# Sheaf pass of a graph kernel: 32 of 52 message columns summed by source in PSUM by TensorE, all 52 gathers of a chunk by GpSimd

## What was changed

TensorE finds no rows any more. GpSimd gathers all 52 columns of a chunk, in a row, after it has issued the chunk's scatters; it scatters only 20 columns. The messages of the other 32 columns are multiplied by a one-hot of the high part of the source (14 values) on VectorE, and TensorE multiplies the result by a one-hot of the low part (7 slices of 128) and accumulates over the whole pass in four PSUM banks, a turn later than before. Each column takes 21 matmuls with 224 moving columns. `spin` and `add_alike` now share a bank, and TensorE waits for ScalarE's copies between them. At the end VectorE copies the banks out, and `finish_sheaf` adds them. ScalarE's steps move with those of TensorE.

```diff
-SPE = 36
+SPE = 32
 SJP = J - SPE
-SG = SPE // QC
-SN = 2 * SG
+SN = SPE // 2
 NQ13 = J // QC
-CUTS = (0, 12, 24, 36, J)
+CUT = SJP // 2
+CUTS = (0, CUT, SJP)
...
-        low = [s.sb(f"low{k}", [P, SPE * P], F16) for k in range(2)]
-        all_src = s.sb("allsrc", [P, J * P], I16)
-        same = [s.sb(f"same{k}", [P, J, P], BF16) for k in range(2)]
+        low = [s.sb(f"low{k}", [P, SPE]) for k in range(2)]
+        all_low = s.sb("alllow", [P, LOW], F16)
+        all_src = s.sb("allsrc", [P, SJP * P], I16)
+        same = [s.sb(f"same{k}", [P, SJP, P], BF16) for k in range(2)]
...
-        low_hot = [s.sb(f"lowhot{k}", [P, NLO, QC * P], BF16) for k in range(2)]
-        high_hot = [s.sb(f"highhot{k}", [P, SPE, NHI]) for k in range(2)]
-        picked = s.sb("picked", [P, 2, W, NHI])
+        low_hot = [s.sb(f"lowhot{k}", [P, 2, LOW], BF16) for k in range(2)]
+        high_hot = [s.sb(f"highhot{k}", [P, SPE, NHI], BF16) for k in range(2)]
+        laid = [s.sb(f"laid{k}", [P, 2, 3, NHI, FD], BF16) for k in range(2)]
...
-        found_ps = [s.ps(f"found{k}", [P, 2, 256]) for k in range(2)]
...
+        by_low = [s.ps(f"bylow{n}", [P, 2, 256]) for n in range(4)]
+        turn_ps, hidden_ps, v_ps = s.ps("turnp", [P, 512]), s.ps("hiddenp", [P, QC * P]), s.ps("vp", [P, 512])
+        added_ps = turn_ps[:, P:P + CUT * MW].rearrange("p (j w) -> p j w", w=MW)
...
                 def scatters(a, first=False, gathers=None):
                     i, k = a.turn, a.k
                     pool.wait_ge(placed[k], i + 1)
-                    if gathers is not None:
-                        ready_to_gather(gathers)
                     pool.sem_inc(g.gate, 1)
-                    for j in range(J):
+                    for j in range(SJP):
...
-                        if gathers is not None and j % 3 == 2 and j // 3 < SJP:
-                            gather(gathers, j // 3)
-                        if j == J // 2 and not (first and k == 0):
+                        if j == SJP // 2 and not (first and k == 0):
...
+                    if gathers is not None:
+                        ready_to_gather(gathers)
+                        for m in range(J):
+                            gather(gathers, m)
...
-                def build_low(a, q, fresh=False):
-                def take(o, a, n, fresh=False):
-                def fetch(o, a, n, first=False, last=False):
+                def lay(a, n, fresh=False):
+                    if not fresh:
+                        dve.wait_ge(put_down, a.c * SN + n - 1)
+                    if n == 0:
+                        dve.wait_ge(shortened, a.c * 3 + 3)
+                    for c in range(2):
+                        m = 2 * n + c
+                        dve.tensor_scalar(low_hot[n % 2][:, c, :], all_low[:, :], low[a.k][:, m:m + 1], None,
+                                          ALU.is_equal)
+                        last = dve.tensor_tensor(
+                            laid[n % 2][:, c, :, :, :],
+                            pieces[a.k][:, :, SJP + m, 0:FD].unsqueeze(2).to_broadcast([P, 3, NHI, FD]),
+                            high_hot[a.k][:, m, :].unsqueeze(1).unsqueeze(3).to_broadcast([P, 3, NHI, FD]), ALU.mult)
+                    last.then_inc(laid_out, 1)
...
                     for n in range(SN):
-                        if fetches:
-                            fetch(o, nxt, n, last=last)
+                        if n < SN - 1:
+                            if scatters:
+                                lay(older, n + 1, fresh=first and n == 0)
+                        elif reflects:
+                            lay(old, 0, fresh=isinstance(old.turn, int) and old.c == 0)
...
+                        if n == 0 and moves:
+                            begin(o, a)
...
-                        if reflects and n == 14:
+                        if reflects and n == 12:
                             find_places(o, old)
-                        if moves and n >= 9:
-                            compare(o, a, range((n - 9) * 6, min(J, (n - 8) * 6)))
-                        if moves and n >= 6:
-                            take_v(a, n - 6)
+                        if moves and 9 <= n <= 12:
+                            compare(o, a, range((n - 9) * 6, min(SJP, (n - 8) * 6)))
+                        if moves and n >= 4:
+                            take_v(a, n - 4)
                     if moves:
+                        prepare(o, a)
                         take_v(a, NQ13 - 1)
...
-                def find(a, n, first=False):
+                def put(a, n, cols, last=False):
+                    if cols.start == 0:
+                        pe.wait_ge(laid_out, a.c * SN + n + 1)
+                    for c in cols:
                         for part in range(3):
                             for k in range(NLO):
+                                done = pe.matmul(by_low[k // 2][:, k % 2, 0:NHI * FD],
+                                                 low_hot[n % 2][:, c, k * P:(k + 1) * P],
+                                                 laid[n % 2][:, c, part, :, :].rearrange("p h f -> p (h f)"),
+                                                 start=False, ...
+                    if cols.stop == 2:
+                        done.then_inc(put_down, 1)
...
+                def turn(a, scatters=True, reflects=True, moves=True, last=False):
+                    old, older = a.prev(), a.prev().prev()
                     for n in range(SN):
-                        if fetches:
-                            find(nxt, n)
-                        if moves and 3 <= n <= 15:
-                            spin(a, n - 3, first)
-                        if moves and 4 <= n <= 16:
-                            hide(a, n - 4, first)
-                        if moves and 5 <= n <= 17:
-                            unhide(a, n - 5, first)
-                        if reflects and 9 <= n <= 12:
-                            add_alike(old, n - 9, first=isinstance(old.turn, int) and old.c == 0)
+                        alike = reflects and 9 <= n <= 10
+                        if scatters:
+                            put(older, n, range(0, 1), last)
+                        if alike:
+                            if moves:
+                                pe.wait_ge(ends_copied, a.c * NQ13 + n - 1)
+                            add_alike(old, n - 9, first=isinstance(old.turn, int) and old.c == 0)
+                        if scatters:
+                            put(older, n, range(1, 2), last)
+                        if alike and moves:
+                            pe.wait_ge(added_out, old.c * 2 + n - 8)
+                        if moves and 1 <= n <= 13:
+                            spin(a, n - 1, isinstance(a.turn, int) and a.c == 0)
+                        if moves and 2 <= n <= 14:
+                            hide(a, n - 2, isinstance(a.turn, int) and a.c == 0)
+                        if moves and 3 <= n <= 15:
+                            unhide(a, n - 3, isinstance(a.turn, int) and a.c == 0)
...
 finish_sheaf:
+                o.link(dve.tensor_tensor(v, v, by_src[:, :, :], ALU.add))
```

More of the change, by code:

```diff
@@ L1953, in sheaf_pass @@
         all_in = s.sem("all_in")
-        index_in, low_in, high_in_s, edges_in, gathered, stored, placed = (
-            [s.sem(f"{n}{k}") for k in range(2)] for n in ("index_in", "low_in", "high_in", "edges_in", "gathered",
-                                                           "stored", "placed"))
+        index_in, edges_in, gathered, stored, placed = (
+            [s.sem(f"{n}{k}") for k in range(2)] for n in ("index_in", "edges_in", "gathered", "stored", "placed"))
         to_add_free = [s.sem(f"to_add_free{k}", 1) for k in range(2)]
@@ L1959, in sheaf_pass @@
         acc = by_edge(sums_d)
-        low_v, all_v = (t.rearrange("(c m) -> c m", m=J * P) for t in (g.low_d, g.src16_d))
-        per_table = J // NSUM
+        all_v = g.src16_d.rearrange("(c m) -> c m", m=J * P)
+        per_table = SJP // NSUM
         def line(view, c, lo, hi):
@@ L1973, in turn @@
                     if not fresh:
-                        sp.wait_ge(gathered[k], i * (16 * SJP))
+                        sp.wait_ge(gathered[k], i * (16 * J))
                     sp.dma_start(index[k][:, :], chunk(g.src_id, i, k)).then_inc(index_in[k], 16)
                     if not fresh:
[L1977 to L1983, removed]
+                        sp.wait_ge(prepared, c - 1)
                     for t, d in ((keep_in[k], g.keep_d), (src_in[k], g.src_fd)):
                         sp.dma_start(t[:, :], chunk(d, i, k)).then_inc(edges_in[k], 16)
+                    sp.dma_start(high_in[k][:, :], chunk(g.high_d, i, k)[:, SJP:]).then_inc(edges_in[k], 16)
                     sp.dma_start(dst_in[k][:, :, :], chunk(by_edge(expand), i, k)).then_inc(edges_in[k], 16)
@@ L2027, in scatters @@
                             pool.sem_inc(to_add_free[b.k], 1)
+                    if gathers is not None:
```

(166 more changed lines are left out.)

62 lines of the change are left out of this document (21 added, 41 removed).

## The program it belongs to

```python
xs, xd = x[src], x[dst]
F_s = householder(reflection(xs, xd)); F_d = householder(reflection(xd, xs))
L_sd = -einsum('eki,ekj->eij', F_s, F_d)
coef = deg_inv_sqrt[src] * deg_inv_sqrt[dst]
msg_s = coef[:, None] * einsum('eij,ej->ei', L_sd, xd)
msg_d = coef[:, None] * einsum('eji,ej->ei', L_sd, xs)
out = relu(x - zeros_like(x).at[src].add(msg_s) - zeros_like(x).at[dst].add(msg_d))
```

## Baseline

| | before |
|---|---|
| time, median of 3 runs | 26761.48 us (26747.24 to 26767.72) |
| the profiled execution | 26778.69 us, span 26776.9 us, mean granted TensorE clock 0.841 |
| TensorE matmul busy in the span | 18154.0 us (68%) |
| VectorE busy | 15657.9 us (58%) |
| ScalarE busy | 1451.2 us (5%) |
| GpSimd busy | 19162.4 us (72%) |
| first gather of the sheaf pass | 13908.3 us from the span's start |
| first and last scatter of the sheaf pass | 14209.0 and 21857.7 us |

### Profiler output for the unedited kernel

One profiled execution on the slowest core, in us unless ns is written; L12 is line 12 of the kernel. 1 busy time (PEld: TensorE's weight loads), 2 busy tenths in 40 slices (PEclk: granted clock), 3 DMA queues, 4 the chain that ended last, 5 costly groups with the idle time before them and its releaser, 6 DMA issues. The chain is left out here.

```text
span 26776.9 us, 418371 instructions
## 1 busy us (share of the span) xinstructions
PE 18154.0 (68%) x155012; PEld 14845.3 (55%) x155012; DVE 15657.9 (58%) x40197; ACT 1451.2 (5%) x3069; POOL 19162.4 (72%) x17828
## 2 busy tenths in 40 slices
PE   0789859999679995999939998898898922000000
PEld 0677744444368885877728888888888820000000
DVE  3688866666658885777736666666667624111111
ACT  0000000000000000000001111111111100000000
POOL 1777767777657775777746888888888863777776
PEclk9999969999879997999969999999999965555555
DMA  5222212222211111111112223223232234111111
GB/s 79 66 72 71 69 43 42 45 48 46 41 33 37 37 37 32 31 32 32 32 19 36 38 36 40 35 36 40 36 39 36 36 20 126 21 21 21 22 21 17
DMA packets 1707126, 1084.65 MB, mean 41 GB/s; under 512 B 1291531, under 2 KB 1565931, under 8 KB 1672139
## 3 DMA queue, kind: packets, MB, share of 16 engines
q0 software_dynamic: 934304, 199.11, 13.0%
q1 hardware_dynamic: 661867, 435.33, 6.9%
q10 hardware_dynamic: 110016, 437.07, 4.2%
HBM read 607.13 MB, written 462.62 MB: 40 GB/s over the span
## 5 line engine op out<-in xcount | busy, mean ns | idle before, releaser
L2018 POOL DMA_INDIRECT bysrc<-sheaf_e_toadd,sheaf_e_torow x3224 | 5193.4, 1611 | 1331.6 <-issue 762.5
L2257 PE MATMUL sheaf_e_found<-sheaf_e_parts,sheaf_e_lowhot 128*128 128x238 bf16 x46872 | 5288.7, 274 | 974.1 <-DVE sheaf_e_lowhot L2069 490.0
L867 PE MATMUL gat_e_found<-gat_e_parts,gat_e_lowhot 128*128 128x266 bf16 (+1 forms) x36456 | 5581.5, 315 | 413.1 <-DVE gat_e_rows L836 259.2
L940 POOL DMA_INDIRECT gat_e_rows<-att_t,gat_e_index x4712 | 4482.5, 951 | 1464.2 <-issue 1434.9
L2257 PEld LDWEIGHTS sheaf_e_found<-sheaf_e_parts,sheaf_e_lowhot 128*128 128x128 bf16 x46872 | 4697.3, 102 | 1412.2 <-issue 592.5
L690 POOL DMA_INDIRECT rgcn_e_rows<-rel_t,rgcn_e_index x4464 | 4232.4, 948 | 1491.4 <-issue 1356.7
L867 PEld LDWEIGHTS gat_e_found<-gat_e_parts,gat_e_lowhot 128*128 128x128 bf16 x36456 | 3592.0, 99 | 2402.1 <-DVE gat_e_rows L836 282.0
L1748 PEld LDWEIGHTS rgcn_e_found<-rgcn_e_parts,rgcn_e_lowhot 128*128 128x128 bf16 x41664 | 4075.1, 101 | 415.8 <-issue 328.7
L1748 PE MATMUL rgcn_e_found<-rgcn_e_parts,rgcn_e_lowhot 128*128 128x224 bf16 x41664 | 4274.3, 266 | 6.7 <-DVE rgcn_e_lowhot L1601 6.7
L690 POOL DMA_INDIRECT typed_e_rows<-typed_t,typed_e_index x3224 | 3049.4, 946 | 996.0 <-issue 982.5
L2609 DVE TENSOR_TENSOR typed_e_weightp<-typed_e_weight,typed_e_rows 128x52 f32<-128x52 f32 x62 | 16.9, 272 | 3539.8 <-DMA typed_e_rows<-typed_t,typed_e_index 3539.8
(11 more groups left out here) (457 smaller groups left out, 16759.4 us busy)
## 6 DMA issues: line engine op xcount, KB each, us to landing
sheaf_e_allsrc<-src_d ACTq DMA_DIRECT2D x62, 1664.0 KB
sumsatt<-gat_e_sums ACTq DMA_DIRECT2D x62, 1404.0 KB
gat_e_rows<-att_t,gat_e_index POOLq DMA_INDIRECT x4712
typed_t<-typed_p_y SPq DMA_DIRECT2D x98, 765.0 KB
rgcn_e_rows<-rel_t,rgcn_e_index POOLq DMA_INDIRECT x4464
sheaf_e_low<-low_d SPq DMA_DIRECT2D x62, 1152.0 KB
sumsatt<-gat_e_sums ACTq DMA_DIRECT2D x62, 1092.0 KB
rgcn_e_low<-low_d SPq DMA_DIRECT2D x124, 512.0 KB
```

The lines of the kernel that those rows point to most:

```text
L867: last = pe.matmul(self.found_ps[n % 2][:, c, 0:self.width * NHI], hot[:, k, col * P:(col + 1) * P], self.table.column(part, k), start=par ...
L940: pool.indirect_dma_start(rows_t[a.k][:, j, :], None, table, rows(index[a.k][:, j:j + 1]))\
L2018: pool.indirect_dma_start(g.by_src[k][r], rows(to_row[k][:, j:j + 1]), to_add[k][:, j, 0:FD], None, compute_op=ALU.add).then_inc(summed[k] ...
L2257: last = pe.matmul(found_ps[n % 2][:, c, 0:W * NHI], hot[:, k, col * P:(col + 1) * P], short.column(part, k), start=part == 0 and k == 0, ...
```

## Expected

GpSimd was taken to bound the pass before; after, stalls between VectorE and TensorE make a turn about 110 us. Sixty turns save 890 us, start and tail some 40 more, giving 25,830 us, range 25,550 to 26,150.

## Measured

The kernel now needs 3.3% less time.

| | before | after |
|---|---|---|
| time, median of 8 runs | 26763.99 us (26747.24 to 26773.55) | 25884.84 us (25874.3 to 25896.29) |
| ratio after to before, 95% interval | | 0.9672 (0.9661 to 0.9682) |
| span of the profiled execution | 26776.9 us | 25872.5 us |
| GpSimd busy in the steady 4000 us of the pass | 3235 us | 3222 us |
| TensorE matmul busy there | 3594 us | 3401 us |

A forecast was written before the change was run, and what follows sets the result against it.

The forecast's parts named there:

- GpSimd as the bound before: Steady sheaf pass before the change: GpSimd's scatters and gathers with their idle time fill 4001 of 4000 us.
- the saving from fewer scatters: GpSimd's queue in the sheaf pass: 20 scatters a turn instead of 52, 20 x 1.98 = 39.5 us.
- Its turn of about 110 us: Sheaf pass after the change: stalls make a turn about 110 us rather than GpSimd's 105, against 124.8 before.
- GpSimd's turn: Sheaf pass after: 20 scatters, 39.5 us, and 52 gathers at 0.946 + 0.31 us, 65.4 us, together 105 us.
- VectorE's new compare and product: VectorE in each turn: 32 compares of about 0.51 us and products of about 0.8 us add 42 us.
- TensorE was busy: TensorE in a turn: drops 85.6 us of matmuls, takes on 69 us, and is busy for about 93 us.
- the stalls: Turn's first half, two buffers: VectorE's steps of about 7 us outlast TensorE's 6.3, so TensorE stalls; turn about 110 us.
- Start and tail: Ends of the sheaf pass: added gathers and a TensorE turn nearly cancel dropped finding and scatters, some 40 us less.
- 60 x 14.8 = 888: Loop of the sheaf pass: sixty turns, each 14.8 us shorter, save 890 us as the prediction rounds it.
- The risk named: VectorE's new product or compare at half rate: over 125 us a turn, kernel about 26,850 us; slower given 0.03.

## Review

### Why the time was right, in part by luck, and which reasons were wrong

**The main cause of the gain.** GpSimd sets the pace of the sheaf pass before and after, and the change gives it less to issue. Before, 52 scatters of 1.977 us and 16 gathers of 1.376 us (with the idle time before each) filled its turn of 124.8 us. After, 20 scatters of 2.100 us and 52 gathers of 1.359 us fill 112.7. Scatters fell by 60.8 us a turn and gathers rose by 48.6. That is 704 us between the first scatter and the last gather. The prediction had GpSimd as the bound before, and the saving from fewer scatters. Its turn of about 110 us was near the measured 112.7, but for another reason than the true one: it gave GpSimd 105 us and the loop of VectorE and TensorE 110, and the runs show GpSimd at 112.7 and that loop at 105.3. The two errors lie the opposite way, so the nearness is luck.

**GpSimd's turn was sized too small.** The prediction said 105 us. It priced a gather in a row by the typed pass (0.946 us), left the scatter at its old 1.61, and put what VectorE's new product does to GpSimd at nothing. Measured are 1.049 to 1.054 and 1.79 us. The main cause is the product that the change adds on VectorE: 32 times a turn, 0.85 us each, it multiplies two operands that both lie in SBUF, and an indirect DMA that GpSimd begins while it runs takes longer. In the timeline of the changed kernel (start, duration in us):

```profile
17056.55 1.02 POOL L1997 DMA_INDIRECT sheaf_e_rows<-sheaf_t,sheaf_e_index  x1 [0.30 <-issue]
...
17057.69 0.84 DVE L2071 TENSOR_TENSOR sheaf_e_laid<-sheaf_e_pieces,sheaf_e_highhot 128x672 bf16<-128x672 bf16 x1
...
17057.87 1.51 POOL L1997 DMA_INDIRECT sheaf_e_rows<-sheaf_t,sheaf_e_index  x1 [0.31 <-issue]
...
17058.81 0.84 DVE L2071 TENSOR_TENSOR sheaf_e_laid<-sheaf_e_pieces,sheaf_e_highhot 128x672 bf16<-128x672 bf16 x1
17059.64 1.03 DVE L2150 TENSOR_TENSOR sheaf_e_twice<-sheaf_e_twice,sheaf_e_pieces 128x832 f32<-128x832 f32 x1
17059.68 1.80 POOL L1997 DMA_INDIRECT sheaf_e_rows<-sheaf_t,sheaf_e_index  x1 [0.30 <-issue]
...
17061.79 0.95 POOL L1997 DMA_INDIRECT sheaf_e_rows<-sheaf_t,sheaf_e_index  x1 [0.31 <-issue]
```

The gather of 1.51 us began while such a product ran, and the one of 1.80 us at the start of a subtraction that also has both operands in SBUF; the one of 0.95 us has nothing of the kind beside it. Counted in the trace over 16000 to 20000 us, some 670 gathers beside no VectorE instruction took 946 ns on average, as in the typed pass, and some 70 beside the running sums alone took 946 too.

What counts is what runs when the gather begins. The 186 gathers that began with over 0.4 us of the product still to run took 1.57 us, on average the rest of the product and 0.82 us more; 40 that began beside an idle VectorE, and saw a product begin 0.4 to 0.6 us later, took 0.946. In a kernel whose product takes its second operand from 16 constants in PSUM, in place of the message pieces in SBUF, 376 gathers began with over 0.4 us of it still to run and took 0.947 us; with the same constants in SBUF, 190 did and took 1.57.

With these constants in PSUM, at the same 847 ns a product, the mean gather fell to 0.984 us and the mean scatter to 1.631, the turn to 105.7 us, and the kernel from 0.967 to 0.952 of the time before; with the same constants in SBUF it was back at 0.967. So the contention with this product costs about 1.5% of the kernel, 6.4 to 7.0 us a turn, most of the 7.7 us by which GpSimd's turn was sized too small. The kernel before shows the same with other instructions. Its scatters had a median of 1.553 us and a mean of 1.61; the 29 in the same 4000 us that began during a 1.88 us subtraction of two SBUF operands took 2.92, and the 147 that began during the mask of the found rows, whose first operand was in PSUM, took 1.56.

The Trainium skill, "SBUF — State Buffer", section "Who interferes with whom", says that a VectorE instruction with two SBUF inputs contends with a GpSimd instruction that reads SBUF, because its second input comes through the shared read interface. These runs agree, 1.05 against 0.98 us a gather. The same section infers that such a product does not hold up the writing of DMA descriptors. For these indirect DMAs as a whole the measurement differs, and it decides: they are held up (1.57 against 0.947 us). Whether it is the writing of descriptors or the reading of the row numbers that waits, no run here separates.

**VectorE and TensorE did not set the turn.** The prediction expected their steps, with only two buffers between them, to stretch it to about 110 us. With 12 of the 52 gathers left out, the kernel took 0.949 of the time before, GpSimd waited 8.3 us a turn and the turn was 105.3 us: that is what the two engines need together. The sums of their busy times were good: VectorE's new compare and product measured 0.457 and 0.848 us, 32 x 1.305 = 41.8 us a turn against 42 predicted (0.51 and 0.8, errors that cancel; scaling the 649 ns for 476 elements in proportion would have given 0.92 for the product). TensorE was busy 3401 / 4000 x 112.7 = 96 us a turn against 93. The mis-sized term is the stalls. The prediction left 110 - 93 = 17 us a turn beside TensorE's work. In the run with 40 gathers TensorE stood idle for 10.4 us a turn. Of these, 213.6 us in 38 turns (5.6 us each) were waits for VectorE to take `v`, and only 126.0 us (3.3 us each) were waits for new one-hots, the stalls that the prediction described. Why the long steps cost no more, the slack of the two buffers or something else, was not tried.

**Start and tail were sized wrong.** The prediction put them at about 40 us less. They are 170 us less: first gather to first scatter took 301 us before and 202 after, last gather to the next stage 313 and 242. Before, GpSimd was busy for 46 of the 301 us, since the first rows had to be found by TensorE; after, it gathers from the first moment (154 of 202 us). The tail has 3 x 20 scatters instead of 3 x 52, which takes about 153 us of work off GpSimd (257.6 us busy before, 104.1 after), but it became only 71 us shorter: TensorE's last turns, 219.9 us busy, now fill it. The prediction named these terms but gave only their sum, so which of them was mis-sized can't be told. A turn saved 12.1 us instead of 14.8, so the loop saved 704 us where 60 x 14.8 = 888 were predicted, and the ends saved 130 us more than predicted. That the two nearly cancelled is luck: 25,830 us predicted, 25,884.84 measured.

**In a row or spread.** The order of GpSimd's queue played no part that can be measured: with the same 52 gathers spread behind the scatters the ratio to the kernel before was 0.968, against 0.967 in a row. In the loop, that TensorE sums 32 columns matters through the scatters that it takes off GpSimd and through the product that it needs from VectorE.

**The other side.** The risk named was that the new product or compare would run at half the rate. Neither did; the product of two broadcast bf16 operands took 848 ns for 672 elements, 1.26 ns each, against 1.36 for the fp32 mask, and the compare 456 ns for 896.

### What to carry to other kernels

Price an engine's queue by rows taken beside the same neighbours that the changed kernel gives it: a gather costs 0.946 us beside an idle VectorE, 1.05 us on average beside 32 products of two SBUF operands in a turn of 112.7 us, and 1.57 us when it begins early in such a product. Where GpSimd's indirect DMAs are the bound, an operand of VectorE's frequent products that can stand in PSUM is worth trying there; here that was shown with constants, and no run had the messages themselves in PSUM. And read start and tail as stretches of their own, by what each engine is idle for, before writing them off as equal.

### What was not expected of the hardware

An indirect DMA on GpSimd waits out a VectorE instruction with two SBUF operands that already runs when it begins, and loses nothing to one that begins 0.4 to 0.6 us later. Beside the 1.03 us subtraction, the 27 gathers that began with over 0.4 us of it left took 1.76 us instead of 0.946. The longest case was one scatter in each turn at 3.30 us, begun with 1.86 us of a product left. The same length of product with one PSUM operand left gathers at 0.947 us. The compare of 896 elements, which reads one tensor, cost a little: 311 gathers that began during it took 1.06 us in the changed kernel, 335 took 1.05 with the product's constants in PSUM.

TensorE's granted clock in the steady stretch was 0.95 of 2.4 GHz before, 0.91 after, and 0.95 again in the two runs with a turn of 105 us. The 0.91 is a mean of the two levels: of the 4000 us the clock stood at 1.2 GHz for 717 us in the changed kernel, 389 before and 416 with the constants in PSUM. Each of the 84 stretches at 1.2 GHz in the changed kernel began in or within 2 us behind an idle time of TensorE, and each of its 71 idle times of over 3 us had one. TensorE stood idle from 17232.9 us for 10.1 us, for example, and the clock was at 1.2 GHz from 17236.8 to 17250.4 us. The wait before its first transpose was about 7.7 us a turn in the changed kernel, and 27.6 us in 38 turns with the constants in PSUM. With GpSimd as the bound the lower clock cost nothing that shows.
